# Last pair of attention heads: residual adds, second norm and head outputs put in another order

## Chip, cores, metric

One NeuronCore of a Trainium2 chip. The metric is the device time of one execution in microseconds; 915.34 us is the median of three runs of the kernel before.

## What is computed

An adaLN transformer block with two batches (b = 0, 1) of S = 1024 rows and D = 256 columns, 16 heads of 128:

```python
h = _layernorm(x, axis=-1) * (1 + ca) + sa
x = x + ga * attn(h)
h = _layernorm(x, axis=-1) * (1 + cb) + sb
x = x + gb * ffn(h)

# attn
scores = jnp.einsum('bhqd,bhkd->bhqk', q, k) / jnp.sqrt(jnp.float32(D_HEAD))
probs = jax.nn.softmax(scores, axis=-1)
values = jnp.einsum('bhqk,bhkd->bhkd', probs, v)
out = jnp.einsum('bsf,fh->bsh', values, w_o)

# ffn
return _qlinear(silu(gate) * up, wq_down, s_down)
```

In `values` the query index q is summed over `probs` alone. So the kernel never multiplies probabilities with v: it needs only, for each key, the sum of its column of the softmax (`colsum`), which scales a row of v times w_o.

## The kernel before

All engines run lists of instructions that are written out by hand and meet through semaphores; each engine works strictly in its own order. Every float32 product is three matmuls of 128x512 on a high and a low part of both operands (names with h and l at the end).

**Pairs and steps.** The heads go in 8 pairs (`pair(p, first, last)`, L441, L570, L853, L1102, one for each engine): the first by itself, six in a loop, the last by itself. A pair has 32 steps t. The four units of eight steps (`QT`) are (head 0, batch 0), (head 1, batch 0), (head 0, batch 1), (head 1, batch 1); a step is one tile of 128 query rows. In step t

- TensorE computes the scores of the tile against all 1024 keys (six matmuls, L762; `run_scores` waits for the exponential of step t - 2, whose bank it takes), then three matmuls of the projection of a unit ahead (L731, as long as there is one: not in steps 23 to 31 of the last pair), then some matmuls of the head outputs (L777, below);
- VectorE takes the maximum (L1072), then for step t - 2 adds the weighted probabilities to `psumw` (L1083, both operands in SBUF; L1080 in the first step of a unit), then the reciprocal for step t - 1 (L1090);
- ScalarE takes the exponential (L628), ahead of it copies of projections (L526, L529), and the scalings below;
- POOL subtracts the high part of a projection (`proj_split`, L394); the scores of a unit's first step wait for the four splits of that unit (L865).

**Head outputs (y).** For each of the 8 row tiles of a batch TensorE makes the product of hT with v times w_o for both heads of the pair (`run_y`, six matmuls of 128x512, two heads side by side). Batch 1 of the pair before is made in steps 0 to 12 (phase 0), batch 0 of the pair in steps 15 to 31 (phase 1). `y_schedule` (L81) spreads the matmuls: up to step 20 only two tiles, since their `colsum` comes in step 19, and then evenly, less what TensorE has otherwise in a step (`other`). `y_scales` (L109) gives the step in which a tile's result is ready to be scaled: ScalarE copies it with the factor `colsum` into one of two halves of `ysc` (`y_scale`, L556, two instructions), and waits there for the adds of the tile two before. POOL adds both heads to `attn` (`y_add`, L406, two instructions, the second behind the first).

**Last pair.** With a tile's last add the attention of batch 0 is complete, and `residual(t)` (L409) on POOL multiplies it by the gate (L414) and adds it to x (L417), right behind the adds: tile 0 in step 19, tile 1 in step 20, and so on. In step 28 VectorE takes the statistics of the first four tiles (`statistics2(0)`, L991 to L997; `STAT_AT`), POOL their rstd (`rstd_block(1, 0)`, L423), and in step 30 VectorE normalises them (`normalise(1, 0)`, L1007; `NORM_AT`).

**Behind the softmax** (L924 to L969) come the head outputs of batch 1 for the last pair, i = 0 to 7, of which ScalarE and POOL scale and add 0 to 3, and VectorE 4 to 7 (`add_y`, L1158). Between them are the column sums of the last unit (`run_sums`, four transposes into `misc` each, which ScalarE's `sum_rows`, L567, sums up), the transposes of the normalised block (`transpose_xn(1, 0)`, L712), and the first of the feed-forward's gate and up products (`gate_up(0, (0,))`, L674 to L676, 12 matmuls). ScalarE turns the transposed block into hTh (`hT_blocks`, L512, four passes over 128x512), VectorE subtracts the low part (`split_hTs`, L1023), and the products wait for that (`hT_lo`). The bank of a head output may come free only late: output 5 waits for the scaling of output 0, output 6 for that of output 1 (list `after`, L947). After output 7 follow the other gate and up blocks, and for each of four blocks of 512 rows the down products and the store.

Of the kernel before, what the change touches and what calls it, by code (L numbers as in the profile page):

```python
# [12 lines left out]
P = 128  # L13
# [6 lines left out]
def adaln_block(nc, x_d, w_qkv_d, w_o_d, wq_gate_d, s_gate_d, wq_up_d, s_up_d, wq_down_d, s_down_d,  # L20
# [60 lines left out]
    def y_schedule(phase, last=False):  # L81


        t0, t1 = YRANGE[phase]
        other = {t: 2 for t in range(STEPS) if t % QT in (CSTEP, CSTEP + 1) or t == T_AT}
        if not last:
            other.update({t: 3 + other.get(t, 0) for t in range(STEPS - QT - 1, STEPS)})
        done = {t0 - 1: 0}
        for t in range(t0, t1 + 1):

            goal, end = (2 * YM, YSUM[phase] + 1) if t <= YSUM[phase] + 1 else (QT * YM, t1)
            load = goal - done[t - 1] + sum(other.get(u, 0) for u in range(t, end + 1))
            n = max(0, -(-load // (end - t + 1)) - other.get(t, 0))

            done[t] = min(done[t - 1] + n, 3 if t == M1_EV else goal) if t < end else goal
        return done
# [26 lines left out]
    with ctx:  # L123
# [38 lines left out]
        siluc = sb("siluc", [P, DC, B])  # L162
        sgu = sb("sgu", [P, GU])
# [116 lines left out]
        STAT_AT, NORM_AT = 28, 30  # L280
# [89 lines left out]
        def _(pool):  # L370
# [70 lines left out]
            def pair(p, first, last):  # L441
                for t in range(STEPS):
# [20 lines left out]
                    for phase, tile in y_scales(t, last):  # L463
                        if not (first and phase == 0):
                            y_add(y_count(p, phase) + tile, tile, 1 - phase)
                            if last and phase:
                                residual(tile)
                    if last and t == STAT_AT:
                        rstd_block(1, 0)
# [6 lines left out]
            residual(QT - 1)  # L476
# [15 lines left out]
        def _(act):  # L492
# [143 lines left out]
            y_scale(y_count(PAIRS, 0) - 1, QT - 1, 0, None)  # L636
            hT_blocks(1, 0)
            for i in range(YP):
                if i < 2:
                    sum_rows(sums_count(PAIRS, -1, i), UNITS - 1, i)  # L640
                y_scale(y_count(PAIRS, 0) + i, i, 1, sums_count(PAIRS, -1, 0), ylast[i])
# [29 lines left out]
        def _(pe):  # L671
# [278 lines left out]
            for i in range(QT):  # L950
                if i == YP - 1:
                    pe.wait_ge(exp_done, PAIRS * STEPS)
                    transpose_xn(1, 0)
                if i == YP + 1:
                    run_sums(PAIRS - 1, UNITS - 1, 0)
                    pe.wait_ge(hT_lo, (NB + 1) * DC)
                    gate_up(0, (0,))
                    run_sums(PAIRS - 1, UNITS - 1, 1)
# [14 lines left out]
        def _(dve):  # L973
# [128 lines left out]
            def pair(p, first, last):  # L1102
                for t in range(STEPS):
# [23 lines left out]
                    if last and t == STAT_AT:  # L1127
                        statistics2(0)
                    if last and t == NORM_AT:
                        normalise(1, 0)  # L1130
# [53 lines left out]

            split_hTs(1, 0)
# [47 lines left out]
```

## Time and profile before

| | |
|---|---|
| median of three runs | 915.34 us (914.18 to 915.52) |
| span of the profiled execution (its own time is not among the three) | 913.1 us |
| TensorE busy | 883.7 us, 97% |
| VectorE busy | 762.2 us, 83% |
| ScalarE busy | 694.2 us, 76% |
| POOL (GpSimd) busy | 551.6 us, 60% |

Times are microseconds from the start of the span. The profile has one row for each instruction, or for neighbours of one kind merged (x6); the busy time of matmuls overlaps, so six scores that start at 0.229 us from each other are given as 1.5 us. A row of a timeline ends with the idle time of the engine before it and the line of what ended it. The granted clock of TensorE is a share of full speed: 1.00 is 2.4 GHz, 0.50 is 1.2 GHz. The last pair takes the stretch from about 700 to 794 us; step 24 starts with the scores at 765.66, step 31 with those at 786.05.

### The profile page before, as it was taken

What the parts mean: (1) busy time and instruction counts of PE and PEld (TensorE: products, weight loads), DVE (VectorE), ACT (ScalarE), POOL (GpSimd) and SP (SyncE); (2) the same over time, 40 slices, a digit from 0 to 9 for tenths busy, and PEclk for the clock granted to TensorE, in tenths of its full rate; (3) what the DMA queues carried; (4) which work ended last, traced back from release to release, by engine and by line L of the source; (5) the groups of instructions that cost most, each with busy time, mean ns of one, the idle gap of its engine ahead of it and who ended that gap; (6) DMA issues with size and microseconds to landing.
All of it is one profiled execution on the core that took longest, in us unless ns stands there. A gap on an engine that the chain in (4) does not pass through costs nothing. (4 is left out here: it accounts for less than half of the span.)

```text
span 913.1 us, 14027 instructions
## 1 busy us (share of the span) xinstructions
PE 883.7 (97%) x4154; PEld 725.0 (79%) x4154; DVE 762.2 (83%) x1009; ACT 694.2 (76%) x1678; POOL 551.6 (60%) x471
## 2 busy tenths in 40 slices
PE   5999999999999999999999999999999998899998
PEld 5778888888888888887878887888888776678887
DVE  5899888888888988898889889888988997977344
ACT  3788888888888888888888888888888776653332
POOL 2566765666576657665757575657575758653223
PEclk9999999999999999999999999999999999999999
DMA  9010001000100010001000010001000000000001
GB/s 286 6 59 1 1 0 36 13 1 1 35 12 0 1 35 12 0 1 35 12 0 0 2 45 0 0 1 46 0 0 1 1 1 1 0 1 13 20 16 46
DMA packets 18296, 16.92 MB, mean 19 GB/s; under 512 B 3264, under 2 KB 17472, under 8 KB 18240
## 3 DMA queue, kind: packets, MB, share of 16 engines
q1 hardware_dynamic: 18240, 16.33, 5.8%
q14 instruction: 40, 0.33, 0.1%
q8 instruction: 16, 0.26, 0.1%
HBM read 14.23 MB, written 2.10 MB: 18 GB/s over the span
## 5 line engine op out<-in xcount | busy, mean ns | idle before, releaser
L762 PE MATMUL score<-qk 128*128 128x512 f32 x1536 | 404.2, 399 | 10.1 <-POOL qk L394 5.8
L1072 DVE TENSOR_REDUCE nmax<-score 128x1 f32<-128x1024 f32 x256 | 311.7, 1217 | 85.2 <-PE score L762 82.4
L762 PEld LDWEIGHTS score<-qk 128*128 128x128 f32 x1536 | 280.9, 189 | 74.3 <-ACT prob L628 9.9
L628 ACT ACTIVATE prob<-score,nmax 128x1024 f32<-128x1024 f32 x256 | 283.8, 1109 | 54.5 <-DVE nmax L1072 53.9
L1083 DVE SCALAR_TENSOR_TENSOR psumw<-prob,rz,psumw 128x1024 f32<-128x1024 f32 x224 | 315.7, 1409 | 0.2
L394 POOL TENSOR_TENSOR qk<-praw,qk 128x512 fp32r<-128x512 f32 x124 | 197.1, 1590 | 188.3 <-ACT qk L529 188.3
L406 POOL TENSOR_TENSOR attn<-attn,ysc 128x256 f32<-128x256 f32 x248 | 240.6, 973 | 69.0 <-ACT ysc L556 59.3
L526 ACT ACTIVATE praw<-proj 128x512 f32<-128x512 f32 x126 | 75.6, 600 | 63.6 <-PE proj L731 61.8
L556 ACT ACTIVATE ysc<-ybank,colsum 128x256 f32<-128x256 f32 x242 | 100.5, 469 | 10.2 <-POOL attn L406 7.7
L731 PE MATMUL proj<-hTh,wqkh 128*128 128x512 f32 x252 | 99.4, 394 | 0.2 <-ACT praw L526 0.2
L731 PE MATMUL proj<-hTh,wqkl 128*128 128x512 f32 x252 | 98.8, 392 | 0.0
L731 PE MATMUL proj<-hTl,wqkh 128*128 128x512 f32 x252 | 98.5, 391 | 0.0
L777 PE MATMUL ybank<-mvoh,hTh 128*128 128x512 f32 x248 | 97.6, 394 | 0.8 <-ACT ysc L556 0.8
L777 PE MATMUL ybank<-mvoh,hTl 128*128 128x512 f32 x248 | 97.1, 392 | 0.0
L777 PE MATMUL ybank<-mvol,hTh 128*128 128x512 f32 x248 | 97.0, 391 | 0.0
L529 ACT ACTIVATE qk<-praw 128x512 fp32r<-128x512 f32 x128 | 81.0, 633 | 4.1
L567 ACT ACTIVATE misc<-misc 128x128 f32<-128x128 f32 x256 | 67.0, 262 | 3.0 <-PE misc L796 3.0
L485 POOL TENSOR_TENSOR qk<-prob,qk 128x512 fp32r<-128x512 f32 (+1 forms) x24 | 31.2, 1303 | 56.6 <-ACT qk L657 56.3
L731 PEld LDWEIGHTS proj<-hTh,wqkh 128*128 128x128 f32 x252 | 47.6, 189 | 11.4 <-ACT praw L526 1.3
L650 ACT ACTIVATE prob<-score 128x512 f32<-128x512 f32 (+1 forms) x24 | 14.3, 597 | 55.1 <-PE score L676 55.1
L777 PEld LDWEIGHTS ybank<-mvoh,hTh 128*128 128x128 f32 x248 | 47.1, 190 | 11.1 <-ACT ysc L556 1.2
L731 PEld LDWEIGHTS proj<-hTh,wqkl 128*128 128x128 f32 x252 | 47.6, 189 | 10.4
(146 smaller groups left out, 1088.6 us busy)
## 6 DMA issues: line engine op xcount, KB each, us to landing
wraw<-in_L_attn_w_qkv SPq DMA_DIRECT2D x24, 256.0 KB, 2.8
x<-in_L_attn_x SPq DMA_DIRECT2D x4, 512.0 KB, 7.2
woraw<-in_L_attn_w_o SPq DMA_DIRECT2D x8, 256.0 KB, 2.6
out<-attn SPq DMA_DIRECT2D x16, 128.0 KB, 1.7
prob<-in_L_wmod SPq DMA_DIRECT2D x2, 512.0 KB, 6.4
wdraw<-in_L_ffn_wq_down SPq DMA_DIRECT2D x1, 704.0 KB, 4.4
attn<-in_L_ffn_wq_gate SPq DMA_DIRECT2D x1, 640.0 KB, 8.4
attn<-in_L_ffn_wq_up SPq DMA_DIRECT2D x1, 640.0 KB, 5.7
```

Source lines behind the costliest of these rows:

```text
L394: nc.gpsimd.tensor_tensor(qk[:, par, 2 * w + 1, cols], praw[:, g % 2, :], f32(qk[:, par, 2 * w, cols]), ALU.subtract).then_inc(proj_lo, 1)
L406: nc.gpsimd.tensor_tensor(attn[:, t, :], attn[:, t, :], ysc[:, i % 2, a * D:(a + 1) * D], ALU.add).then_inc(y_added, 1)
L526: nc.scalar.activation(praw[:, g % 2, :], bank[:, :], ACT.Copy, scale=1.0 if w else SCALE)\
L529: nc.scalar.activation(qk[:, par, 2 * w, blk * BANK:(blk + 1) * BANK], praw[:, g % 2, :], ACT.Copy).then_inc(proj_hi, 1)
L556: last = nc.scalar.activation(ysc[:, i % 2, a * D:(a + 1) * D], bank[:, a * D:(a + 1) * D], ACT.Copy, scale=colsum[:, 2 * b + a, i:i + 1])
L567: last = nc.scalar.activation(tile, tile, ACT.Copy, accum_out=colsum[:, unit, at:at + 1])
L628: nc.scalar.activation(prob[:, t % 4, :], score[t % 2][:, :, :], ACT.Exp, bias=nmax[:, t % 4:t % 4 + 1], scale=1.0, accum_out=zsum[:, t % ...
L731: last = nc.tensor.matmul(bank[:, :], *mms[m], start=m == 0, stop=m == YM - 1)
L762: last = nc.tensor.matmul(score[buf][:, h, :], st[:, tile], mov[:, h * BANK:(h + 1) * BANK], start=n == 0, stop=n == 2)
L777: last = nc.tensor.matmul(bank[:, :], st[:, c, t * P:(t + 1) * P], mov[:, c, :], start=m == 0, stop=m == YM - 1)
L1072: nc.vector.tensor_reduce(nmax[:, t % 4:t % 4 + 1], score[t % 2][:, :, :], AX.XY, ALU.max, negate=True).then_inc(max_done, 1)
L1083: last = nc.vector.scalar_tensor_tensor(psumw[:, par, :], prob[:, buf, :], rz[:, buf:buf + 1], psumw[:, par, :], ALU.mult, ALU.add)
```

## The change

All of it is in the last pair and behind it.

- `y_schedule`: in phase 1 of the last pair the steps 21 and 22 count two matmuls more of other work, so head outputs move back. In steps 21 to 31 there were 4 4 4 4 4 4 2 1 3 3 3 of their matmuls, and are now 2 2 4 4 4 4 2 2 4 4 4.
- POOL: residual i is done in step 24 + i, or in the step of its tile's adds if that is later (`RESID_AT`); residual 7 behind the last step. `rstd_block(1, 0)` comes behind all eight.
- VectorE: `statistics2(0)` and `normalise(1, 0)` come behind the last accumulation.
- ScalarE: a Silu of one column right after the last scaling of phase 1 (its table is loaded there), then both column sums and the scalings 0 and 1, then the blocks hT, then the scalings 2 and 3.
- TensorE: behind the softmax the column sums and head outputs 0 to 6 come first; the transposes and the first gate and up products stand ahead of output 7, where they stood ahead of outputs 3 and 5.

```diff
--- before.py
+++ after.py
@@ -85,6 +85,8 @@
         other = {t: 2 for t in range(STEPS) if t % QT in (CSTEP, CSTEP + 1) or t == T_AT}
         if not last:
             other.update({t: 3 + other.get(t, 0) for t in range(STEPS - QT - 1, STEPS)})
+        elif phase:
+            other.update({t: 2 + other.get(t, 0) for t in range(YSUM[1] + 2, STEPS - QT - 1)})
         done = {t0 - 1: 0}
         for t in range(t0, t1 + 1):
 
@@ -160,6 +162,7 @@
         modc = sb("modc", [P, 4, DC, B])
         cT = sb("cT", [P, DC, B])
         siluc = sb("siluc", [P, DC, B])
+        silu_set = sb("silu_set", [P, 1])
         sgu = sb("sgu", [P, GU])
         sdn = sb("sdn", [P, DC])
         stats = sb("stats", [P, NT, 6])
@@ -277,7 +280,8 @@
 
         GUARD_AT = (4, 6, 8, 10)
 
-        STAT_AT, NORM_AT = 28, 30
+        RESID_AT = {i: max(STEPS - QT + i, t) for t in range(STEPS + 1)
+                    for phase, i in y_scales(t, True) if phase}
 
         def gu_bank(n, half):
 
@@ -463,17 +467,19 @@
                     for phase, tile in y_scales(t, last):
                         if not (first and phase == 0):
                             y_add(y_count(p, phase) + tile, tile, 1 - phase)
-                            if last and phase:
-                                residual(tile)
-                    if last and t == STAT_AT:
-                        rstd_block(1, 0)
+                    for i in range(QT):
+                        if last and RESID_AT[i] == t:
+                            residual(i)
 
             pair(0, True, False)
             with pool.Fori(1, PAIRS - 1) as p:
                 pair(p, False, False)
             pair(PAIRS - 1, False, True)
             y_add(y_count(PAIRS, 0) - 1, QT - 1, 0)
-            residual(QT - 1)
+            for i in range(QT):
+                if RESID_AT[i] >= STEPS:
+                    residual(i)
+            rstd_block(1, 0)
             for i in range(YP):
                 y_add(y_count(PAIRS, 0) + i, i, 1)
             rstd_block(1, 1)
@@ -634,11 +640,19 @@
                 pair(p, False, False)
             pair(PAIRS - 1, False, True)
             y_scale(y_count(PAIRS, 0) - 1, QT - 1, 0, None)
+
+            nc.scalar.activation(silu_set[:, :], siluc[:, 0, 0:1], ACT.Silu)
+
+            def y_scale_last(i):
+                y_scale(y_count(PAIRS, 0) + i, i, 1, sums_count(PAIRS, -1, 0), ylast[i])
+
+            sum_rows(sums_count(PAIRS, -1, 0), UNITS - 1, 0)
+            y_scale_last(0)
+            y_scale_last(1)
+            sum_rows(sums_count(PAIRS, -1, 1), UNITS - 1, 1)
             hT_blocks(1, 0)
-            for i in range(YP):
-                if i < 2:
-                    sum_rows(sums_count(PAIRS, -1, i), UNITS - 1, i)
-                y_scale(y_count(PAIRS, 0) + i, i, 1, sums_count(PAIRS, -1, 0), ylast[i])
+            y_scale_last(2)
+            y_scale_last(3)
 
             def ffn_act(n):
                 k = n % HK
@@ -949,13 +963,14 @@
                      (y_scaled, n + 2), (y_direct, 1)]
             for i in range(QT):
                 if i == YP - 1:
+                    run_sums(PAIRS - 1, UNITS - 1, 0)
+                if i == YP + 1:
+                    run_sums(PAIRS - 1, UNITS - 1, 1)
+                if i == QT - 1:
                     pe.wait_ge(exp_done, PAIRS * STEPS)
                     transpose_xn(1, 0)
-                if i == YP + 1:
-                    run_sums(PAIRS - 1, UNITS - 1, 0)
                     pe.wait_ge(hT_lo, (NB + 1) * DC)
                     gate_up(0, (0,))
-                    run_sums(PAIRS - 1, UNITS - 1, 1)
                 for m in range(YM):
                     run_y(n, i, m, 1, ylast[i], after[i])
 
@@ -1124,10 +1139,6 @@
                         run_acc(p, t - 2)
                     if not (first and t < 1):
                         run_rz(p, t - 1)
-                    if last and t == STAT_AT:
-                        statistics2(0)
-                    if last and t == NORM_AT:
-                        normalise(1, 0)
 
             def flat(ap):
                 return ap[:, :, :, :].rearrange("p a c n -> p (a c n)")
@@ -1182,6 +1193,8 @@
                 nc.vector.tensor_tensor(attn[:, t, :], attn[:, t, :], x[:, t, :], ALU.add)\
                   .then_inc(out_done, 1)
 
+            statistics2(0)
+            normalise(1, 0)
             split_hTs(1, 0)
             statistics2(1)
```

How the instructions stand. POOL from its last splits of projections on (qk<-praw; attn<-attn,ysc are adds, attn<-attn,gates and x<-x,attn a residual), before:

```order
L394 TENSOR_TENSOR qk<-praw,qk 128x512 x3
L406 TENSOR_TENSOR attn<-attn,ysc 128x256 x2
L414 TENSOR_TENSOR attn<-attn,gates 128x256
L417 TENSOR_TENSOR x<-x,attn 128x256
L394 TENSOR_TENSOR qk<-praw,qk 128x512
L406 TENSOR_TENSOR attn<-attn,ysc 128x256 x2
L414 TENSOR_TENSOR attn<-attn,gates 128x256
L417 TENSOR_TENSOR x<-x,attn 128x256
L394 TENSOR_TENSOR qk<-praw,qk 128x512
L406 TENSOR_TENSOR attn<-attn,ysc 128x256 x2
L414 TENSOR_TENSOR attn<-attn,gates 128x256
```

and with the change:

```order
L398 TENSOR_TENSOR qk<-praw,qk 128x512 x3
L410 TENSOR_TENSOR attn<-attn,ysc 128x256 x2
L398 TENSOR_TENSOR qk<-praw,qk 128x512
L410 TENSOR_TENSOR attn<-attn,ysc 128x256 x2
L398 TENSOR_TENSOR qk<-praw,qk 128x512
L410 TENSOR_TENSOR attn<-attn,ysc 128x256 x2
L418 TENSOR_TENSOR attn<-attn,gates 128x256
L421 TENSOR_TENSOR x<-x,attn 128x256
L410 TENSOR_TENSOR attn<-attn,ysc 128x256 x2
L418 TENSOR_TENSOR attn<-attn,gates 128x256
L421 TENSOR_TENSOR x<-x,attn 128x256
```

Both splits (now L398) have lost the residuals ahead of them; residuals follow the adds of later tiles.

POOL at the end of the pair, up to rstd and the adds behind the softmax, before:

```order
L406 TENSOR_TENSOR attn<-attn,ysc 128x256 x2
L414 TENSOR_TENSOR attn<-attn,gates 128x256
L417 TENSOR_TENSOR x<-x,attn 128x256
L423 TENSOR_TENSOR rstd<-mv,minus_half 128x4
L406 TENSOR_TENSOR attn<-attn,ysc 128x256 x2
L414 TENSOR_TENSOR attn<-attn,gates 128x256
L417 TENSOR_TENSOR x<-x,attn 128x256
L406 TENSOR_TENSOR attn<-attn,ysc 128x256 x2
L414 TENSOR_TENSOR attn<-attn,gates 128x256
L417 TENSOR_TENSOR x<-x,attn 128x256
L406 TENSOR_TENSOR attn<-attn,ysc 128x256 x8
```

and with the change:

```order
L410 TENSOR_TENSOR attn<-attn,ysc 128x256 x2
L418 TENSOR_TENSOR attn<-attn,gates 128x256
L421 TENSOR_TENSOR x<-x,attn 128x256
L410 TENSOR_TENSOR attn<-attn,ysc 128x256 x2
L418 TENSOR_TENSOR attn<-attn,gates 128x256
L421 TENSOR_TENSOR x<-x,attn 128x256
L410 TENSOR_TENSOR attn<-attn,ysc 128x256 x2
L418 TENSOR_TENSOR attn<-attn,gates 128x256
L421 TENSOR_TENSOR x<-x,attn 128x256
L427 TENSOR_TENSOR rstd<-mv,minus_half 128x4
L410 TENSOR_TENSOR attn<-attn,ysc 128x256 x8
```

The instruction for rstd has moved behind the last four residual instructions and the adds of the tiles 6 and 7.

TensorE around the transposes of the normalised block (score<-ident,praw), before:

```order
L777 MATMUL score<-mvol,hTh 128x512
L777 MATMUL score<-mvoh,hTl 128x512
L712 MATMUL score<-ident,praw 128x128 x8
L777 MATMUL score<-mvoh,hTh 128x512
L777 MATMUL score<-mvol,hTh 128x512
```

and with the change:

```order
L791 MATMUL proj<-mvol,hTh 128x512
L791 MATMUL proj<-mvoh,hTl 128x512
L726 MATMUL score<-ident,praw 128x128 x8
L688 MATMUL score<-hTh,wguh 128x512
L689 MATMUL score<-hTl,wguh 128x512
```

Ahead of the transposes stands head output 6 (into proj) instead of 2, and behind them the gate and up products (score<-hTh,wguh) follow at once instead of head output 3.

## Rows read from the trace of the kernel before

**Rows 1.** Waits of TensorE, 740 to 830: engine, line, releaser; us, times, longest.

```profile
PE score L762 <- POOL qk L394: 4.1, 2, 3.3
PE score L762 <- ACT prob L628: 2.6, 2, 2.0
```

**Rows 2.** Timeline of TensorE, 757 to 808: start us, us, line, operands, count, [idle].

```profile
765.66 2.58 PE L762 MATMUL score<-qk 128*128 128x512 f32 x6 [3.27 <-POOL qk L394]
...
769.65 1.54 PE L762 MATMUL score<-qk 128*128 128x512 f32 x6
...
771.94 1.52 PE L762 MATMUL score<-qk 128*128 128x512 f32 x6
...
786.05 2.51 PE L762 MATMUL score<-qk 128*128 128x512 f32 x6 [2.04 <-ACT prob L628]
...
793.92 1.03 PE L712 MATMUL score<-ident,praw 128*128 128x128 f32 x8
...
799.04 0.50 PE L674 MATMUL score<-hTh,wguh 128*128 128x512 f32 x1 [0.88 <-DVE hTl L1023]
...
807.36 0.39 PE L674 MATMUL score<-hTh,wguh 128*128 128x512 f32 x1
```

**Rows 3.** Windows: length, busy us (instructions) by engine, granted clock, DMA.

```profile
765.70:769.50 3.80, 3.80 (x10) 2.96 (x11) 1.23 (x2) 0.00 (x0) 3.49 (x6) 0.55 0.00 0
...
807.40:913.10 105.70, 101.21 (x565) 85.51 (x563) 58.53 (x110) 36.28 (x61) 35.93 (x30) 1.00 0.06 21
```

**Rows 4.** Timeline of POOL, 757 to 832.

```profile
761.87 0.73 POOL L414 TENSOR_TENSOR attn<-attn,gates 128x256 f32<-128x256 f32 x1
...
763.36 2.25 POOL L394 TENSOR_TENSOR qk<-praw,qk 128x512 fp32r<-128x512 f32 x1
...
780.64 1.59 POOL L414 TENSOR_TENSOR attn<-attn,gates 128x256 f32<-128x256 f32 x1
...
783.72 1.03 POOL L423 TENSOR_TENSOR rstd<-mv,minus_half 128x4 f32<-128x4 f32 x1 [0.67 <-DVE mv L997]
...
804.54 4.58 POOL L406 TENSOR_TENSOR attn<-attn,ysc 128x256 f32<-128x256 f32 x6 [2.57 <-ACT ysc L556]
```

**Rows 5.** Timeline of ScalarE, 757 to 808.

```profile
759.88 0.64 ACT L529 ACTIVATE qk<-praw 128x512 fp32r<-128x512 f32 x1
...
763.89 0.83 ACT L556 ACTIVATE ysc<-ybank,colsum 128x256 f32<-128x256 f32 x2
...
794.60 0.78 ACT L512 ACTIVATE wraw<-score,modc 128x512 f32<-128x512 f32 x1 [0.19 <-issue]
...
796.61 0.79 ACT L512 ACTIVATE hTh<-score,modc 128x512 fp32r<-128x512 f32 x1
```

**Rows 6.** Timeline of VectorE, 757 to 808.

```profile
768.27 1.23 DVE L1072 TENSOR_REDUCE nmax<-score 128x1 f32<-128x1024 f32 x1 [3.72 <-PE score L762]
...
780.29 1.36 DVE L1083 SCALAR_TENSOR_TENSOR psumw<-prob,rz,psumw 128x1024 f32<-128x1024 f32 x1
...
781.64 1.38 DVE L991 BATCH_NORM_STATS2 stats<-x 128x6 f32<-128x256 f32 x4
...
783.55 1.22 DVE L1072 TENSOR_REDUCE nmax<-score 128x1 f32<-128x1024 f32 x1
...
785.95 1.20 DVE L1072 TENSOR_REDUCE nmax<-score 128x1 f32<-128x1024 f32 x1
...
788.62 2.69 DVE L1007 TENSOR_SCALAR praw<-x,mv,rstd 128x256 f32<-128x256 f32 x4
791.23 1.21 DVE L1072 TENSOR_REDUCE nmax<-score 128x1 f32<-128x1024 f32 x1
...
795.13 1.57 DVE L1083 SCALAR_TENSOR_TENSOR psumw<-prob,rz,psumw 128x1024 f32<-128x1024 f32 x1
```

**Rows 7.** POOL by line and form, 719.13 to 740.5, then 764 to 784.

```profile
L406 POOL TENSOR_TENSOR attn<-attn,ysc 128x256 f32<-128x256 f32 x10 | 12.6, 1268 | 0.4
...
L406 POOL TENSOR_TENSOR attn<-attn,ysc 128x256 f32<-128x256 f32 x8 | 8.0, 999 | 2.2 <-ACT ysc L556 1.9
```

## The prediction

> **What bounds the kernel now.** I read the page first. TensorE is busy for 97% of the span, and the other engines for less than 84%, so a gain has to come from time in which TensorE stands still or runs slowly. Then the waits from 740 to 830 us, since the change touches the last pair and what follows it. Of the waits for which TensorE stands there, two sorts matter: for POOL's split of the projections (4.1 us) and for ScalarE's exponentials (2.6 us) [rows 1]. The timeline of TensorE shows both. It idles 3.27 us before the scores of step 24 at 765.66 and 2.04 us before those of step 31 at 786.05. Behind the first gap six scores and four head outputs take 3.99 us (765.66 to 769.65); the same ten take 2.29 us a step later [rows 2]. The granted clock in that stretch averages 0.55, so most of it ran at the lower of the two levels, 1.2 GHz [rows 3]. A gap of two to three us thus costs its own length and 1.7 us more.
>
> Why the gaps arise is on POOL and VectorE. POOL did residual(1) at 761.87 and only then the split, at 763.36, for which the scores of step 24 waited; the split's input had been ready since 760.5 (759.88 + 0.64) [rows 4, 5]. The second gap is VectorE's: statistics at 781.64 and the normalisation of 2.69 us at 788.62 stand between maxima on which the exponentials wait [rows 6].
>
> After the softmax (last maximum 791.23, last accumulation over at 796.70) the order is: eight transposes at 793.92, the first gate and up products at 799.04, the rest of them from 807.36 [rows 2, 6]. From there to the end TensorE is busy for 101.21 of 105.70 us [rows 3], and nothing in the change touches that stretch. So I compare the two kernels at one point: **the start of the second gate and up block, 807.36 before**.
>
> **Part 1, residuals out of steps 19 to 23: the first gap closes.** POOL's split of step 22 then waits only for its input at 760.5. It has twice the elements of an add; an add alone takes 0.76 us (six in 4.58), so I estimate 1.3 for the split, with the 2.25 of 763.36, beside an accumulation, as the upper end [rows 4]. It ends at 761.8 (at most 762.8). TensorE has four head output matmuls fewer by then (20, not 24), so it is free at 761.5 or so. Scores of step 24 start at 761.8 instead of 765.66, at full clock, and are read by VectorE 1.54 us later: the maximum of step 24 starts at 763.4, where it started at 768.27 [rows 2, 6].
>
> **Part 2, statistics and normalisation out of steps 28 and 30: the second gap closes.** Steps 24 to 31 are then VectorE's. TensorE needs 2.3 us a step at full clock [rows 2]; VectorE needs 2.40 (783.55 to 785.95) where nothing holds its accumulation and 2.67 (785.95 to 788.62) where something does [rows 6]. I take 2.5: seven steps, 17.5 us, so the last maximum starts at 780.9 instead of 791.23. The last accumulation is over 5.47 us after it (791.23 to 796.70), so at 786.4. Up to here the change wins **10.3 us**. That TensorE has one more matmul in each of the steps 29 to 31 costs nothing, because VectorE's step is longer.
>
> **Part 3, what POOL still owes.** The first normalisation needs rstd, and POOL's instruction for it now stands behind everything else of phase 1: the adds of the tiles 2 to 7 (12 instructions), all eight residuals (16), then rstd. Before, it stood ahead of the tiles 6 and 7, and two residuals were done by 763.4. The first of these 28 can start at 764.0: the scaling that stood at 763.89 comes 0.7 us earlier, because steps 22 and 23 are shorter by four matmuls and it is the first of step 24 [rows 5]. Until 786.4 POOL works beside VectorE's accumulations, which read two operands from SBUF as POOL does. What an instruction costs there has two bounds. Where POOL had no gap at all (719 to 740 us) the same adds took 1.27 us each; where it had gaps and VectorE a long stall (764 to 784) they took 1.00 [rows 7]. An add alone takes 0.76 (six in 4.58) [rows 4]. I take 1.27, because POOL will have no gap. In 22.4 us it then does 17.6 of the 28; the other 10.4 at 0.77 take 8.0 us: **rstd starts at 794.4**. With 1.00 it would be 22.4 done, 5.6 left, and 790.7.
>
> How these engines hold each other up shows in one row: an instruction of POOL that started at 780.64, in the middle of an accumulation of VectorE that began at 780.29, took 1.59 us and so ended 0.66 us after that accumulation [rows 4, 6]. It waited it out and then ran.
>
> The Trainium skill, "SBUF — State Buffer", section "Who interferes with whom", says that a VectorE instruction with two SBUF inputs and a GpSimd instruction reading SBUF take one shared pair in turn, the loser blocking fully. Taken strictly it speaks against packing 28 instructions beside the accumulations, and leads to the slower rival below; the trace agrees on the single row, and not on whether overheads overlap.
>
> **Part 4, from rstd to the second block.** rstd takes 1.03 us [rows 4] and ends at 795.45; the normalisation 2.69 us [rows 6], 798.15. ScalarE, VectorE and TensorE follow one another now with nothing between them: 0.68 us from transposes to ScalarE's first pass (793.92 to 794.60), 2.8 us of ScalarE (four passes, 794.60 to 797.40), 0.9 us for the second subtraction [rows 2, 5], the last estimated from the 5.12 us that the whole took before. That is 4.4 us, and the first block starts at 802.6. TensorE has nothing to hide it with: its head outputs 3 to 6 have been moved ahead of the transposes. Output 6 waits for its second scaling, that for POOL's add of tile 7, which is over at 794.4 - 1.6 = 792.8; with 0.83 and 1.37 us it ends at 795.0. So TensorE stands for 3.1 us, does eight transposes, and stands for about 3.5 us. Both are longer than the 2.04 us that cost it its clock. The first block and the last head output are 18 matmuls at 0.229 = 4.1 us, with 1.7 us for the clock: the second block starts at 808.4. Bounds: 1.7 less if the clock holds, 0.3 more if the transposes run slowly too.
>
> ScalarE's table load (an edit with it) moves from in front of the first Silu into the time after the last exponential. TensorE did not wait for the load, and ScalarE waits for POOL there: nothing either way. Neither transfers nor SP's queue are touched.
>
> **Sum.** -10.3 us at the last maximum, given back by POOL's 28 instructions and the bare chain after them: 808.4 - 807.36 = **+1.0 us**. The profiled span is 913.1 us, 2.2 less than the median of the runs, 915.34; I put the change on the median: **916.3 us**. A measurement of this kernel can tell about 0.2%, 1.8 us, so the forecast is no change that can be told, with a lean to slower.
>
> **Rivals.**
> Slower: *POOL and the accumulations take strict turns.* Ten accumulations of 1.28 us (1.36 at 780.29, less the 0.08 in which the next instruction has begun), one of them shorter by 0.5, hold 12.3 of the 22.4 us [rows 6]; 10.1 us at 0.77 are 13 instructions, 15 are left, rstd starts at 797.9, 3.5 us later than in my sum: **919.8 us**. For it: the 1.59 us row. Against it: the 1.27 us of the gapless stretch already contain such waits. It decides from a start of rstd at 795.3 on, from where the kernel is slower by over 0.2%; half of the way there is enough.
> Faster: *POOL keeps the pace of 764 to 784*, 1.00 us. rstd at 790.7, 3.7 us earlier: **912.6 us**. For it: the same instructions in the same steps. Against it: POOL could run alone there while VectorE stood for 3.7 us, and had waits of its own.
> *The first gap stays*, because the scores of step 24 find another late partner (the change would not do what it says). Steps 24 to 31 lie 5.5 us later, POOL gets 27.9 us beside them, does 22, and has 6 left: rstd at 796.5, **918.4 us**. Against it: the split's input and TensorE's free time are both in the trace.
> *The clock holds* at the first block: 914.6, inside my own case.
>
> **Chances.** My case 0.50, strict turns or something on the way to them 0.33, POOL's quick pace 0.12, the gap that stays 0.05. Hence faster 0.12, the same 0.50, slower 0.38. The range runs from 913.3 (between my case and the quick pace) to 919.0 (most of strict turns); two in ten stay outside. Both signs hold chance, so my case alone: 914.6 to 917.2.
>
> **What would show it.** Right if TensorE has no gap over 1 us from 757 to 782; if the last maximum starts at 780 to 782; if POOL's 28 instructions run without a gap up to rstd at 794 to 796; if TensorE stands twice, before and after the transposes, for 2 to 4 us each, with a granted clock well below 1 behind; and if the stretch from the second block to the end is still 105.7 us. Wrong if rstd starts before 792, if VectorE's steps 24 to 31 take 2.8 us or more, or if the loops before the last pair change at all.

## The result, and the profile after

The changed kernel takes **916.58 us** (median of 20 runs, 915.53 to 919.97), the kernel before, run beside it, 914.57 us (912.90 to 915.52). The ratio is 1.0026, with a 95% interval from 1.0019 to 1.0032: **slower by 2.4 us (1.7 to 2.9)**; the medians alone differ by 2.0. The forecast of 916.3 us lies 0.3 us from the median, but its likeliest case read "no change that can be told, with a lean to slower", and this is slower by a little more than the 0.2% named there as the bound.

The profiled execution took 915.63 us with a span of 913.8 us, against 913.1 before. TensorE's waits from 755 to 812 (engine, line, releaser; us, times, longest):

```profile
PE score L726 <- DVE praw L1022: 3.3, 1, 3.3
PE score L688 <- DVE hTl L1038: 2.8, 1, 2.8
PE proj L791 <- ACT ysc L562: 1.4, 1, 1.4
PE misc L810 <- DVE psumw L1098: 0.8, 1, 0.8
PE score L776 <- ACT prob L634: 0.7, 3, 0.3
PE score L776 <- POOL qk L398: 0.2, 1, 0.2
```

In the same stretch the kernel before waited 5.9 us in front of scores (3.3 for POOL and 2.6 for ScalarE; the other 0.8 us of [rows 1] lies further ahead) and 1.5 us behind the softmax (0.9 for hTl, 0.6 for ysc). The waits in front of scores have become 0.9 us, and those behind the softmax the first four rows, 8.3 us. The timeline of TensorE gives their places (start, length, line, operands, count, idle before):

```profile
761.42 1.66 PE L776 MATMUL score<-qk 128*128 128x512 f32 x6 [0.24 <-POOL qk L398]
...
793.30 0.50 PE L791 MATMUL proj<-mvoh,hTh 128*128 128x512 f32 x1 [1.45 <-ACT ysc L562]
...
798.24 1.48 PE L726 MATMUL score<-ident,praw 128*128 128x128 f32 x8 [3.27 <-DVE praw L1022]
802.51 0.79 PE L688 MATMUL score<-hTh,wguh 128*128 128x512 f32 x1 [2.80 <-DVE hTl L1038]
803.11 0.63 PE L689 MATMUL score<-hTl,wguh 128*128 128x512 f32 x1
...
805.62 0.40 PE L689 MATMUL score<-hTl,wguh 128*128 128x512 f32 x1
...
808.14 0.39 PE L688 MATMUL score<-hTh,wguh 128*128 128x512 f32 x1
```

The scores of step 24 start at 761.42 (765.66 before), and at 808.14 the second gate and up block (807.36 before) [rows 2]. Between 802.51 and 805.62 a matmul takes 0.63 us, from there 0.40: the engine came out of two idles at the lower clock. The windows tell the same (length, then busy us by engine: PE, PEld, DVE, ACT, POOL; granted clock, DMA):

```profile
757.00:782.00 25.00, 24.07 (x107) 18.72 (x106) 23.81 (x31) 19.23 (x51) 21.07 (x20) 1.00 0.00 1
782.00:793.50 11.50, 9.29 (x43) 6.90 (x42) 6.26 (x14) 6.25 (x21) 10.79 (x12) 1.00 0.00 0
793.50:808.00 14.50, 8.44 (x32) 6.40 (x32) 9.41 (x21) 5.71 (x16) 8.14 (x11) 0.76 0.01 1
808.00:913.80 105.80, 101.38 (x566) 85.65 (x564) 58.46 (x110) 34.75 (x59) 33.26 (x26) 1.00 0.06 21
```

From 757 to 782 TensorE is now busy for 24.07 of 25 us at full clock; before it was 21.12 us at 0.93. From 793.5 to 808 it is busy for 8.44 of 14.5 us at 0.76; before, from 793.5 to 807.4, it was 12.39 of 13.9 us at 1.00. The last stretch is what it was [rows 3]. VectorE's timeline:

```profile
780.43 1.20 DVE L1087 TENSOR_REDUCE nmax<-score 128x1 f32<-128x1024 f32 x1
...
784.71 1.57 DVE L1098 SCALAR_TENSOR_TENSOR psumw<-prob,rz,psumw 128x1024 f32<-128x1024 f32 x1
...
794.95 3.14 DVE L1022 TENSOR_SCALAR praw<-x,mv,rstd 128x256 f32<-128x256 f32 x4 [6.54 <-POOL rstd L427]
```

The last maximum stands at 780.43 (791.23 before) [rows 6]: the softmax is over more than ten microseconds earlier. Then VectorE waits 6.54 us for POOL's rstd. POOL's own timeline says what it does meanwhile:

```profile
766.08 0.74 POOL L418 TENSOR_TENSOR attn<-attn,gates 128x256 f32<-128x256 f32 x1
766.90 1.62 POOL L421 TENSOR_TENSOR x<-x,attn 128x256 f32<-128x256 f32 x1
...
779.30 1.73 POOL L418 TENSOR_TENSOR attn<-attn,gates 128x256 f32<-128x256 f32 x1
...
785.27 1.59 POOL L418 TENSOR_TENSOR attn<-attn,gates 128x256 f32<-128x256 f32 x1
...
793.20 0.73 POOL L421 TENSOR_TENSOR x<-x,attn 128x256 f32<-128x256 f32 x1
793.89 1.02 POOL L427 TENSOR_TENSOR rstd<-mv,minus_half 128x4 f32<-128x4 f32 x1
```

From 763.58 to 793.89 it runs its 28 instructions without a gap. An instruction that meets one of VectorE's accumulations takes 1.6 to 1.7 us, one that meets none 0.73. The Trainium skill ("SBUF — State Buffer", section "Who interferes with whom") says that of a two-input instruction of VectorE and a read of GpSimd's one blocks the other for its whole length; by that rule the trace agrees for the single instruction: the one at 766.90 met an accumulation that ran from 766.64 to 767.91, and ended at 768.52, 0.61 us behind it.

### The profile page after: what moved, and what is told of

Its sections match the earlier page's. It is cut to its first block and busy times, and to the rows that moved or that the text cites. A ratio compares the mean times of both kernels' runs of the same rounds, so it can differ in the third digit from the quotient of the medians.

```text
span 913.8 us, 14028 instructions
## 1 busy us (share of the span) xinstructions
PE 882.9 (97%) x4154; PEld 723.6 (79%) x4154; DVE 760.3 (83%) x1009; ACT 693.8 (76%) x1679; POOL 551.6 (60%) x471
## 5 line engine op out<-in xcount | busy, mean ns | idle before, releaser
L398 POOL TENSOR_TENSOR qk<-praw,qk 128x512 fp32r<-128x512 f32 x124 | 195.1, 1574 | 190.8 <-ACT qk L535 190.8
```

The costliest lines, as they stand in the source:

```text
L398: nc.gpsimd.tensor_tensor(qk[:, par, 2 * w + 1, cols], praw[:, g % 2, :], f32(qk[:, par, 2 * w, cols]), ALU.subtract).then_inc(proj_lo, 1)
```

## The experiments

Two theories. **A, POOL's queue:** the 28 instructions ahead of rstd set the transposes, the softmax that ends earlier only waits for them, and behind rstd a chain without cover takes what is left. **B, the rival:** the lower clock behind the two long idles is the loss, or one of the small edits (the table load, the schedule), and POOL's order matters little.

Profiled executions differ far ahead of the change: TensorE's wait for ScalarE's gates at some 47 us is 0.5 us in most and 2.0 in e2, e3, e4 and e11, and these four come to the last pair at 750.5 to 751.5 us by the instruction named next, the others at 747.9 to 749.3. So the traces are compared from one instruction ahead of the changed stretch, VectorE's multiply (psumw, no second operand) that starts at 748.81 before and 748.04 after. In us from there:

| kernel | last maximum | rstd | transposes | first block | second block | ratio to before (95%) |
|---|---|---|---|---|---|---|
| before | 42.42 | 34.91 | 45.11 | 50.23 | 58.55 | 1 |
| the changed kernel | 32.39 | 45.85 | 50.20 | 54.47 | 60.10 | 1.0026 (1.0019, 1.0032) |
| e1, one residual behind | 32.37 | 44.21 | 48.57 | 52.85 | 59.89 | 1.0005 (0.9994, 1.0016) |
| e2, four behind | 32.40 | 40.28 | 44.79 | 49.16 | 53.70 | 0.9965 (0.9949, 0.9982) |
| e3, filler | 32.42 | 45.90 | 50.22 | 54.53 | 59.28 | 1.0011 (0.9999, 1.0023) |
| e4, first gap alone | 39.62 | 35.38 | 42.12 | 48.98 | 57.30 | 0.9977 (0.9966, 0.9988) |
| e5, e2 with cover | 32.39 | 40.25 | 44.76 | 49.15 | 52.18 | 0.9932 (0.9919, 0.9945) |
| e6, residuals where they were | 37.97 | 46.13 | 50.53 | 54.81 | 60.62 | 1.0038 (1.0023, 1.0052) |
| e7, old schedule | 32.74 | 44.71 | 49.06 | 53.80 | 60.13 | 1.0015 (1.0006, 1.0023) |
| e8, no early table load | 32.39 | 45.84 | 50.19 | 54.47 | 60.31 | 1.0027 (1.0018, 1.0036) |

By the second block each kernel has done the same matmuls (e5 in another order, e3 with 24 more that nobody reads), and from there to the end all take 105.7 to 105.9 us. The ratios rest on 5 (e5) to 12 runs of a variant, each against the kernel before run in the same session; the times in the table are those of one profile each.

**e1, one residual behind rstd**

```diff
-                        if last and RESID_AT[i] == t:
+                        if last and i < 7 and RESID_AT[i] == t:
                             residual(i)
...
-            for i in range(QT):
-                if RESID_AT[i] >= STEPS:
-                    residual(i)
             rstd_block(1, 0)
+            for i in range(7, QT):
+                residual(i)
```

> The changed kernel with one move on POOL: residual 7 (two instructions, 1.5 us) comes behind the first rstd instead of ahead of it. Theory A (POOL's queue up to rstd sets the start of the normalisation, and everything behind follows at a fixed distance): rstd starts 1.5 to 1.6 us earlier, at about 792.3 instead of 793.9, the transposes at 796.7 instead of 798.2, the second gate and up block at 806.6 instead of 808.1; time 1.6 us (0.17%) under the changed kernel, so about 1.0008 of the kernel before. Rival B (TensorE's own list sets it: head output 6 waits for its bank, and the chain behind the transposes has a length of its own): rstd moves, the second block stays at 808.

Two instructions fewer ahead of rstd bring it 1.64 us forward (two at 0.82), and the transposes and the first block with it, by 1.6 us each. At the second block only 0.2 us of that is left in this profile: the first block and two output matmuls ran at half clock from 801.19 to 807. TensorE's timeline:

```profile
801.19 0.79 PE L687 MATMUL score<-hTh,wguh 128*128 128x512 f32 x1 [3.21 <-DVE hTl L1037]
...
806.48 0.63 PE L790 MATMUL ybank<-mvoh,hTh 128*128 128x512 f32 x1
```

Over 11 runs the kernel is at 1.0005, 0.2% better than the change (the intervals just part, at 1.0016 and 1.0019), more than this one execution shows. A holds up to the first block; what the clock takes behind it needed more (e9 to e11).

**e2, four residuals behind rstd**: the same edit with 4 in place of 7.

> The changed kernel with residuals 4 to 7 (eight instructions) behind the first rstd. Theory A: rstd can then start only when VectorE has the statistics, which it had at 788.4, so rstd starts at about 788.5, the normalisation ends at 792.5, head output 6 at 793 (its bank is free early), the transposes start at 793, the second block at about 803: 5 us under the changed kernel and 3 us (0.3%) under the kernel before, ratio 0.996 to 0.997. TensorE still stands 2.5 to 3.5 us behind the transposes and its clock still falls. Rival B: not more than 1.5 us faster than the changed kernel. Rival C (an extra cost: the four residuals, now beside the normalisation, hold VectorE up): the normalisation takes 4 us or more and half of the gain is gone.

Eight instructions fewer: rstd 5.57 us earlier, transposes 5.41, first block 5.31, second block 6.40, and the kernel at 0.9965, faster than both. Against the kernel before that is 3.2 us by the runs and 4.85 by this trace, whose clock did not fall behind the idle (3.6 by a second trace, e11). VectorE's timeline:

```profile
791.26 0.17 DVE L1011 TENSOR_SCALAR mv<-mv 128x4 f32<-128x4 f32 x1
792.58 3.20 DVE L1021 TENSOR_SCALAR praw<-x,mv,rstd 128x256 f32<-128x256 f32 x4 [1.14 <-POOL rstd L427]
```

and POOL's:

```profile
782.52 8.40 POOL L410 TENSOR_TENSOR attn<-attn,ysc 128x256 f32<-128x256 f32 x6
791.51 1.03 POOL L427 TENSOR_TENSOR rstd<-mv,minus_half 128x4 f32<-128x4 f32 x1 [0.60 <-DVE mv L1011]
```

The wait of 6.54 us has become 1.14, and now it is rstd that waits, 0.60 us, for the statistics. So POOL's queue is off the path here, and the ten microseconds that the softmax gives are partly kept. This run decides for A: with eight residual instructions fewer ahead of rstd, and the gaps closed and the table load as in the change, the kernel is faster than before. The full clock of this profile is not the reason: in e11, the same kernel, the clock fell, and the second block still stands 5.1 us ahead of the changed kernel's (54.97 against 60.10).

**e3, a filler around the transposes.** Two dozen matmuls whose result nobody reads; the outputs stay what they are.

```diff
                     pe.wait_ge(exp_done, PAIRS * STEPS)
+                    pe.wait_ge(sums_done, sums_count(PAIRS, -1, 1))
+                    for f in range(12):
+                        nc.tensor.matmul(misc[:, :], hTh[:, 0, S:S + P], mvoh[:, 0, :], start=True, stop=True)
                     transpose_xn(1, 0)
+                    for f in range(12):
+                        nc.tensor.matmul(misc[:, :], hTh[:, 0, S:S + P], mvoh[:, 0, :], start=True, stop=True)
```

> The changed kernel with 24 matmuls of 128x512 more on TensorE whose results are thrown away (into the bank misc, between its last read and its next use): twelve ahead of the transposes and twelve behind them, in the two stretches in which TensorE stood 3.3 and 2.8 us. Theory A's last term (the lower clock behind those gaps costs 1.7 us at the first block and a few tenths at the transposes): granted clock 1.00 in that stretch, second block at 806.0 to 806.5 instead of 808.1, time 1.7 to 2.1 us under the changed kernel. Rival D (the clock does not matter, since ScalarE and VectorE set the chain, or the extra matmuls delay it as much as they help): time within 0.6 us of the changed kernel.

TensorE's timeline:

```profile
798.30 2.88 PE L973 MATMUL misc<-mvoh,hTh 128*128 128x512 f32 x12
801.72 1.09 PE L726 MATMUL score<-ident,praw 128*128 128x128 f32 x8 [0.54 <-DVE praw L1027]
802.57 3.00 PE L976 MATMUL misc<-mvoh,hTh 128*128 128x512 f32 x12
806.03 0.50 PE L688 MATMUL score<-hTh,wguh 128*128 128x512 f32 x1 [0.47 <-DVE hTl L1043]
...
809.29 0.50 PE L791 MATMUL ybank<-mvoh,hTh 128*128 128x512 f32 x1 [0.25 <-DVE attn L1174]
```

Everything up to the first block stands where it stood, and the clock stays full. That wins 0.8 us at the second block (60.10 to 59.28), not the 1.5 us that the distance from the first block was longer than 18 matmuls of 0.229 (5.63 against 4.1): the output of tile 7 now comes to its bank before VectorE has emptied it and starts 0.5 us late (twelve matmuls from 806.03 end at 808.78), of which the profile marks 0.25 as idle. Measured it is 0.15% better than the change (1.0011 against 1.0026; the intervals overlap at 1.0019 to 1.0023). So the clock is a part of the loss: 0.8 of the 1.6 us in the profiles, and 1.4 of the 2.4 us in the runs, where the overlap leaves its size open. In the profile a full clock does not bring back the kernel before (59.28 against 58.55); the runs cannot tell that (1.0011, with 0.9999 in the interval). The filler does not remove rstd's late start (45.90), which is A's.

**e4, the first gap alone, in the kernel before.**

```diff
-                            if last and phase:
+                            if last and phase and tile > 1:
                                 residual(tile)
+                    if last and t == 22:
+                        residual(0)
+                        residual(1)
```

> The kernel before with one move on POOL: residuals 0 and 1 come behind the last projection split, in step 22, instead of in steps 19 and 20. Everything else (statistics in step 28, normalisation in step 30, order behind the softmax) is as before. Theory A (the 3.3 us gap ahead of step 24 and the 1.7 us of lower clock behind it came from those two residuals alone): scores of step 24 at about 761.5 instead of 765.66, no lower clock there, and the second block at about 802.5 instead of 807.36; time 4.5 to 5 us (0.5%) under the kernel before, ratio about 0.995. The gap ahead of step 31 stays. Rival E (something else in the steps 22 to 31 takes up the time, VectorE's statistics or POOL's later instructions): ratio 0.998 or more.

The gap before step 24 is gone, and 0.23% are won, 2.1 us (1.25 in this trace), where gap and clock together were 5 us (3.27 and 1.7) and A had expected 4.5 to 5: that expectation missed. VectorE's timeline in step 30:

```profile
787.66 3.26 DVE L1010 TENSOR_SCALAR praw<-x,mv,rstd 128x256 f32<-128x256 f32 x4 [1.54 <-POOL rstd L423]
```

POOL, which has more to do between 763 and 786, starts rstd at 786.60, and VectorE's normalisation waits 1.54 us for it in front of the last maximum, which before it did not. The last maximum comes 2.8 us earlier only (42.42 to 39.62). What of that is missing at the second block stands in TensorE's timeline:

```profile
793.34 1.97 PE L715 MATMUL score<-ident,praw 128*128 128x128 f32 x8 [3.50 <-ACT prob L631]
...
795.53 0.63 PE L780 MATMUL score<-mvol,hTh 128*128 128x512 f32 x1
```

An idle of 3.50 us ahead of the transposes, and the lower clock behind it, where they took 1.03 us before [rows 2]. So even with the statistics in their place, POOL's queue and the next idle take back half of a closed gap or more.

**e5, e2 with cover behind the transposes.** The head output of tile 7 is put between transposes and first block, and VectorE's add of tile 4, which frees its bank, ahead of the second subtraction.

```diff
                     transpose_xn(1, 0)
-                    pe.wait_ge(hT_lo, (NB + 1) * DC)
-                    gate_up(0, (0,))
                 for m in range(YM):
                     run_y(n, i, m, 1, ylast[i], after[i])
+            pe.wait_ge(hT_lo, (NB + 1) * DC)
+            gate_up(0, (0,))
...
             normalise(1, 0)
-            split_hTs(1, 0)
-            statistics2(1)
-
             dve.wait_ge(y_added, y_count(PAIRS, 0) * 2)
             dve.wait_ge(sums_done, sums_count(PAIRS, -1, 1))
             add_y(YP)
+            split_hTs(1, 0)
+            statistics2(1)
```

> Residuals 4 to 7 behind the first rstd (as in the run before with four behind) and, with it, work put under the bare chain: head output 7 stands on TensorE between the transposes and the wait for hT, and VectorE adds head output 4 (which frees output 7's bank) right behind the normalisation, ahead of the two subtractions. Theory A (the chain from transposes to the first gate and up block is 4.4 us long whatever TensorE does, and 3.3 us of it were bare): the first block starts where it did, output 7 is hidden, the second block comes 1.4 us earlier, time 1.4 us (0.15%) under the kernel with four behind, ratio to the kernel before about 0.995. Rival F (the early add delays the subtractions on VectorE, or TensorE waits for it): gain under 0.5 us, ratio 0.9965.

TensorE's timeline:

```profile
793.42 1.03 PE L725 MATMUL score<-ident,praw 128*128 128x128 f32 x8
794.21 0.48 PE L790 MATMUL ybank<-mvoh,hTh 128*128 128x512 f32 x1
...
797.81 0.50 PE L687 MATMUL score<-hTh,wguh 128*128 128x512 f32 x1 [1.98 <-DVE hTl L1037]
...
800.84 0.50 PE L687 MATMUL score<-hTh,wguh 128*128 128x512 f32 x1
```

The idle of 3.34 us in e2 is 1.98 us: the difference is the six output matmuls, which now lie in it. The granted clock is full in this profile. **908.13 us against 914.47 before: 0.68% faster, the best of all** (5 runs, 907.93 to 908.85).

**e6, the residuals right behind their adds again.** Without the schedule's two lines, statistics and normalisation still behind the softmax.

```diff
-        elif phase:
-            other.update({t: 2 + other.get(t, 0) for t in range(YSUM[1] + 2, STEPS - QT - 1)})
...
-        RESID_AT = {i: max(STEPS - QT + i, t) for t in range(STEPS + 1)
+        RESID_AT = {i: t for t in range(STEPS + 1)
```

> The changed kernel with the residuals (and the spread of the head outputs) of the kernel before: each residual right behind its tile's adds from step 19 on. So the gap ahead of step 24 comes back, and only statistics and normalisation are out of the steps. Theory A (POOL's queue sets rstd, and steps 24 to 31 have slack): the last maximum comes 4.8 us later than in the changed kernel, but POOL has 24 instead of 28 instructions left from step 24 on, and rstd starts within 1 us of the changed kernel's; time within 1 us of the changed kernel, ratio 1.001 to 1.004. Rival G (the steps are on the path, every us of a gap counts): 4 to 5 us slower than the changed kernel, ratio 1.007.

TensorE's timeline:

```profile
765.58 2.08 PE L774 MATMUL score<-qk 128*128 128x512 f32 x6 [3.40 <-POOL qk L396]
```

The wait for POOL's split is back, 3.40 us with the lower clock behind it (0.65 from 765.6 to 769.2), and the last maximum comes 5.6 us later than in the changed kernel. Yet rstd starts only 0.28 us later and the second block 0.5 us. Steps 24 to 31 have more than five microseconds of slack in the changed kernel: the work on POOL, not the softmax, sets the end. The first gap, half of the sum's 10.3 us, is worth some 0.1% here (1.0038 against 1.0026, intervals that overlap).

**e7 and e8, the small edits undone**: the schedule's lines (the first two of the diff above) alone, and the early Silu alone:

```diff
-            nc.scalar.activation(silu_set[:, :], siluc[:, 0, 0:1], ACT.Silu)
```

> The changed kernel with only the spread of head outputs undone: 4 4 4 4 4 4 2 1 3 3 3 matmuls in steps 21 to 31 again. Theory A: steps 24 to 31 are VectorE's and POOL's, TensorE's share of them does not matter; POOL may begin its adds up to 1 us earlier since tiles 2 and 3 are ready a step earlier, and rstd comes 0 to 1 us earlier: ratio 1.001 to 1.003. Rival H (the spread is what keeps TensorE from being late for the scores of step 24): a gap of over 0.5 us ahead of step 24 and a time over the changed kernel's.

> The changed kernel without the Silu of one column, so that the table is loaded in front of the first real Silu again. Theory A: ScalarE waits for POOL behind the softmax anyway, and the first product on VectorE (809.26) stands behind the add of head output 7; the load of 1.28 us then ends at about 808.3 and hides too: time within 0.5 us of the changed kernel. Rival I (the load delays the first gate and up product on VectorE, and with it the later blocks): 1 to 1.3 us slower than the changed kernel.

With the old schedule rstd starts 1.1 us earlier, since POOL's first add of the row stands at 762.09, not at 763.58. The first block keeps 0.7 of it. At the second nothing is left in this profile (the transposes took 1.94 us and most of the first block 0.63 a matmul); the runs say 1.0015 against 1.0026, intervals that overlap. The table load changes nothing: 1.0027.

**e9 to e11, the same kernels once more**: the changed kernel, e1 and e2, one profile each, for the clock.

> The changed kernel once more, for the granted clock behind its two long idles. Measured from VectorE's multiply at 748 us, its transposes began at +50.20 and lasted 1.48 us, its first block stood at +54.47 and its second at +60.10, of which the lower clock took about 1.5 us. If the clock behind a long idle is the kernel's own, the second block stands at +60.1 again, within 0.2. If it differs from one execution to the next, the first block still stands at +54.3 to +54.7 and the second anywhere from +58.6 (no fall) to +61.5 (all 18 matmuls at half clock).

> The kernel that moves tile 7's residual alone behind rstd, once more. Its first profile had the first block at +52.85 and the second at +59.89, 7.04 us apart, since 17 of 18 matmuls ran at the lower clock. Own to the kernel: 7.0 again. Differs between executions: 4.1 to 7.3, and if it is nearer to 5.6, as in the changed kernel's profile, then the 1.6 us that POOL gives back earlier are seen at the second block too (+58.5).

> The kernel that moves four residuals behind rstd, once more. Its first profile kept the full clock behind an idle of 3.34 us: first block at +49.16, second at +53.70, 4.54 us apart. Own to the kernel: 4.5 again. Differs between executions: 4.1 to 7.3, with the first block still at +49.2 to +49.6.

From the same instruction, first and second block: e9 54.49 and 60.26, e10 52.87 and 59.82, e11 49.14 and 54.97. The first block repeats to 0.02 us in all three. The distance to the second repeats in e10 (6.95, 7.04 in the first profile) and nearly in e9 (5.77, 5.63), but in e11 it is 5.83 where it had been 4.54. TensorE's timeline of e11:

```profile
799.64 0.50 PE L687 MATMUL score<-hTh,wguh 128*128 128x512 f32 x1 [3.38 <-DVE hTl L1037]
801.13 0.59 PE L687 MATMUL score<-hTh,wguh 128*128 128x512 f32 x1
801.52 0.63 PE L688 MATMUL score<-hTl,wguh 128*128 128x512 f32 x1
```

and of e2, the same kernel:

```profile
800.39 0.50 PE L687 MATMUL score<-hTh,wguh 128*128 128x512 f32 x1 [3.34 <-DVE hTl L1037]
...
803.44 0.50 PE L790 MATMUL ybank<-mvoh,hTh 128*128 128x512 f32 x1
```

After the same idle the clock fell in the one execution, and only some 1.5 us after the work had begun again, and did not fall in the other. Own to the kernel is where the first block starts; what the clock takes behind it is not. The single times of these executions are 916.61, 916.67 and 913.04 us, beside one of the kernel before at 913.79. e10 is no shorter than e9: its second block stands 0.44 us nearer to the common instruction, which itself comes 0.5 us later (749.34 against 748.83). That e1 is faster than the change rests on its 11 runs.

## Why the prediction came out as it did

The forecast is written in the times of the kernel before. The changed kernel's profile stands 0.77 us ahead of that one already at the common multiply (748.04 against 748.81), and e9, the same kernel again, stands at 748.83. So the close match in absolute times below is in part luck; "late by" is counted from the common multiply.

**Part 1, the mechanism right, late by 0.4 us.** Scores of step 24 at 761.42 (forecast 761.8), their maximum at 763.11 (763.4), late by 0.5. The split of step 22 took 1.54 us (759.83) where 1.3 was taken.

**Part 2, right.** Last maximum 780.43 (780.9), late by 0.3; last accumulation over at 786.28 (786.4), late by 0.65, since the last two took 1.57 us each, beside POOL's instructions. The windows' 24.07 of 25 us say that TensorE had no gap to speak of; the longest idle in front of scores is 0.27 us.

**Part 3, the mechanism right, late by 0.25 us.** 28 instructions without a gap, rstd at 793.89 (794.4, and 794 to 796 as the sign of being right: just outside in this profile, and 794.69 in e9). The pace beside accumulations was 1.23 us (19 instructions from 763.58 to 786.94) where 1.27 was taken. The rival of strict turns said 797.9 and POOL's quick pace 790.7: both fall. The single rows of 1.6 to 1.7 us are strict turns; but every second instruction or so fell under a maximum and ran in 0.73.

**Part 4, the chain was right, its sizes not all.** Transposes at 798.24 (798.15), first block 802.51 (802.6), second 808.14 (808.4). One term was mis-sized: the normalisation took **3.14 us, not 2.69**, because POOL's adds run beside it from its first instruction to its last; it took 3.14 to 3.26 in every variant. In absolute times the early start of the profile hid that. The 0.9 us for the second subtraction does not follow from the 5.12 us it was said to come from (5.12 less 0.68 and 2.8 is 1.64); it took 0.78 us (ScalarE done at 801.73, first block 802.51).

**The sum, the step that failed: +1.0 us.** From the common multiply the forecast stands at 59.6 (808.4 less 748.81), the two profiles at 60.10 and 60.26, and before at 58.55: **+1.6 us, not +1.0**. The 0.5 of the first profile are rstd +0.25, rstd to transposes +0.60 (0.45 of it the normalisation), transposes to first block -0.18, and first to second block -0.17. The runs say +2.4 (1.7 to 2.9). That the median of 916.58 us came within 0.3 us of the forecast is luck: the forecast took 915.34 us for the kernel before, which measured 914.57 beside the change, and put too little on top. The remainder of some 0.8 us between traces and runs was not located. One candidate is the clock, whose share differs from execution to execution. Another is the wait at some 47 us, far ahead of the change, which was 0.5 us in these three profiles and 2.0 in four of the variants'; how often it is long in the runs of either kernel is not known. So few profiles can't tell these apart, and no run here settled it.

**The chances.** "The same" had 0.50 and "slower" 0.38, and slower it was, though by the likeliest mechanism, with larger sizes, and not by the slower rival's: +2.4 us lies past the 1.8 us that the forecast called undecidable. A central value of +1.0 with terms uncertain by half a microsecond each and a bound at +1.8 left "slower" more room than strict turns alone.

**Not in the forecast:** ScalarE. Its scaling of phase 1 waited 2.42 us for POOL's adds as well (785.29), since each add frees the buffer that the next scaling writes. It cost nothing, as TensorE had other outputs to do.

## What to carry to other kernels

When work is moved to close gaps on a busy engine, count what the helper engine owes ahead of the next thing on the path: the ten microseconds won on the softmax went to VectorE's wait for one small instruction behind 28, and moving eight of them behind it turned +0.26% into -0.35%. Then look at what now stands bare behind that point, and put independent work of the stalled engine there (-0.68% in all). Compare profiles from an instruction just ahead of the change, and trust an effect under 0.2% to many runs, not to two spans.

## What the hardware showed that was not expected

- **The lower clock is not a fixed price of an idle.** Its cost is taken as the distance from the first to the second block, less the 4.1 us of 18 matmuls at full clock. Behind idles of 3.27 and 2.80 us it cost the changed kernel some 1.5 us in two executions. Behind 1.7 and 3.21 us it cost e1 nearly 3 us in two. Behind a single idle of 3.34 and 3.38 us it cost e2 nothing in one execution (granted clock 1.00 from 800.4 to 804.9) and 1.3 us more in the other (e11). The Trainium skill ("TensorE: Matmul & The Clock Gate", section "Part 1: The HAM clock gate") says that the number of matmuls at the lower clock varies from run to run of one kernel; by that rule the trace agrees for e2, with 4.54 against 5.83 us for the same 18 matmuls and their waits.
- **VectorE's normalisation is held up by POOL's adds, and they not by it.** Four instructions with one operand from SBUF took 2.35 us at 816.14 in the kernel before, beside one subtraction of POOL (816.91, 1.43 us), 2.69 with POOL's instructions beside most of it, 3.14 with adds beside all of it; POOL's four adds at 794.89 took 3.05 us, 0.76 each, as if alone. With the accumulations both are held up, and POOL more: there its instructions double, and the accumulations of the changed kernel took 1.27 to 1.57 us (up to 1.82 in the kernel before, at 762.66).
